# A causal attention pipeline with squares two steps later, evictions first in a step, and a lag of three steps

**Profile.** The page is one execution under the profiler, slowest core; times in us unless marked ns, Lnnn a source line. Parts: engine busy times, 40 slices in busy tenths (PEclk is TensorE's granted clock), DMA queues, the critical chain, the costliest instruction groups (busy, mean ns, idle before and its releaser), DMA issues.

```text
span 4364.1 us, 57364 instructions; the slowest of 8 cores (4335.7 to 4364.1 us)
## 1 busy us (share of the span) xinstructions
PE 4116.5 (94%) x19634; PEld 1894.7 (43%) x19634; DVE 1153.2 (26%) x2021; ACT 939.0 (22%) x1702; POOL 121.1 (3%) x232
## 2 busy tenths in 40 slices
PE   3689989899878999999999999999999999999999
PEld 1244444444433444444444444444444444444444
DVE  3346656566654111111111111111110000000000
ACT  2235555555554111111111111111110000000000
POOL 0000000000000000000000000000000000000000
PEclk9899999999999999999999999999999999999999
DMA  6142242322222434433443443444336776667763
GB/s 167 58 80 54 50 85 66 71 66 58 60 53 67 113 82 105 96 92 90 105 89 92 95 105 83 99 96 88 93 93 206 248 231 208 224 198 248 231 189 115
DMA packets 237299, 507.34 MB, mean 116 GB/s; under 512 B 18912, under 2 KB 101088, under 8 KB 232160
## 3 DMA queue, kind: packets, MB, share of 16 engines
q0 software_dynamic: 31040, 134.23, 17.5%
q1 hardware_dynamic: 118944, 201.66, 13.9%
q10 hardware_dynamic: 87040, 167.79, 12.3%
HBM read 545.56 MB, written 100.66 MB: 148 GB/s over the span
## 4 chain that ended last, share of the span: by engine, by line
PE 83%; issue 5%; ACT 4%; DVE 4%; DMA 3%; ACTq 0%; DVEq 0%; SPq 0%; POOL 0%; POOLq 0%
PE pb L734 25%; PE pb L703 20%; PE pb L714 20%; PE pb L522 5%; PE pb L545 4%; ACT at L1037 2%; DMA w<-wkq 2%; PE pb L620 2%; PE pb L603 1%; PE pb L690 1%; PE pb L724 1%; DMA xt<-x 1%; PE pb L504 1%; DVE ln_stats L794 1%; DMA whi<-wkq 1%
## 5 line engine op out<-in xcount | busy, mean ns | idle before, releaser
L734 PE MATMUL pb<-wring,u_sl 128*128 128x512 bf16 x5120 | 1107.2, 379 | 3.2 <-DVE foldst L952 3.2
L703 PE MATMUL pb<-xnT,w1sl 128*128 128x512 bf16 x4096 | 927.3, 379 | 0.0
L714 PE MATMUL pb<-xnT,w3sl 128*128 128x512 bf16 x4096 | 925.8, 379 | 0.0
L734 PEld LDWEIGHTS pb<-wring,u_sl 128*128 128x128 bf16 x5120 | 501.3, 98 | 609.0 <-issue 6.5
L703 PEld LDWEIGHTS pb<-xnT,w1sl 128*128 128x128 bf16 x4096 | 401.0, 98 | 483.6 <-issue 1.4
L714 PEld LDWEIGHTS pb<-xnT,w3sl 128*128 128x128 bf16 x4096 | 400.8, 98 | 483.3
L948 DVE TENSOR_TENSOR hidst<-silust,pb 128x512 bf16<-128x512 f32 x256 | 176.1, 688 | 1546.9 <-ACT silust L1086 1544.3
L522 PE MATMUL pb<-xnT,whi 128*128 128x512 bf16 x2048 | 526.9, 387 | 2.8 <-ACT xnT L982 2.8
L1090 ACT ACTIVATE ust<-pb 128x512 bf16<-128x512 f32 x256 | 152.9, 597 | 1602.1 <-PE pb L690 1602.1
L1037 ACT ACTIVATE at<-pb,rstdk 128x512 bf16<-128x512 f32 (+3 forms) x640 | 385.4, 619 | 200.7 <-PE pb L603 171.6
L880 DVE TENSOR_TENSOR acc<-acc,at 128x512 f32<-128x512 f32 (+3 forms) x512 | 304.9, 595 | 211.2 <-ACT at L1037 162.8
(11 more groups left out here) (79 smaller groups left out, 1558.3 us busy)
## 6 DMA issues: line engine op xcount, KB each, us to landing
wring<-wcat ACTq DMA_DIRECT2D x320, 512.0 KB, 5.2
w<-wkq SPq DMA_DIRECT2D x64, 512.0 KB, 4.0
w1sl<-w POOLq DMA_DIRECT2D x64, 512.0 KB, 5.7
w3sl<-w POOLq DMA_DIRECT2D x64, 512.0 KB, 8.0
w2f<-w2p POOLq DMA_DIRECT2D x64, 512.0 KB, 10.0
u_scr<-ust SPq DMA_DIRECT2D x256, 128.0 KB, 3.2
wcat<-foldst SPq DMA_DIRECT2D x128, 256.0 KB, 3.7
u_sl<-u_scr SPq DMA_DIRECT2D x32, 1024.0 KB, 7.7
```

The lines of the kernel that those rows point to most:

```text
L703: mm = pe.matmul(ps_g[cb][:], w1sl[bb][:, dc * 128:(dc + 1) * 128], xnT[:, dc * T + tc * 512: dc * T + tc * 512 + 512], start=(dc == 0), s ...
L714: mm = pe.matmul(ps_u3[cb][:], w3sl[bb][:, dc * 128:(dc + 1) * 128], xnT[:, dc * T + tc * 512: dc * T + tc * 512 + 512], start=(dc == 0), ...
L734: return pe.matmul(ps_d[i][:], u_sl[:, kb * 512 + ttl * 128: kb * 512 + ttl * 128 + 128], wring[n % NWR][:, (kb % 2) * 1024 + dd5 * 512: ( ...
```

**Timings so far.**

- time, median of 3: 4367.66 us (lowest 4366.67)
- the profiled execution's own time; its span: 4365.62 us; 4364.1 us
- spans of the 8 cores: 4335.7 to 4364.1 us
- TensorE matmul busy: 4116.5 us (94%)
- VectorE, ScalarE busy: 1153.2 us (26%), 939.0 us (22%)
- the chain that ended last, by engine: PE 83%, issue 5%, ACT 4%, DVE 4%, DMA 3%

**Computes.**

```python
xn = layernorm(x)                                   # x: [8, 2048, 2048] f32
# attention, 16 heads of 128
q, k, v = xn @ Wq.T, xn @ Wk.T, xn @ Wv.T           # split into heads
q, k = (layernorm(y * gamma + beta) for y in (q, k))
attn = tril((q * 128 ** -0.5) @ k.T) ** 2           # squares in place of a softmax
o = (attn @ v) / (attn.sum(-1, keepdims=True) + 1e-5)
y_attn = o @ Wo.T
# feed-forward
hidden = fwht(silu(xn @ W1.T) * (xn @ W3.T))        # Walsh-Hadamard over 8192
out = x + y_attn + hidden @ W2.T
```

**Modification.** ScalarE squares the tile of CENTRES[s] in step s+2 in place of step s, behind that step's weights. The key statistics, which read the squares, come at step s+3 in place of s+2. VectorE puts its eviction of the centred tile ahead of the step's masks and sums; it stood behind them and behind the output's scaling. The values are weighted 3 steps after the scores in place of 2, with 5 `at` tiles in place of 4; the share-out of projection units over the steps is worked out with the new lag.

```diff
-LAG = 2
+LAG = 3
+SQ_LAG = 2
...
         _s = max(_e + 2, _ce + 1)
         CENTRES.setdefault(_s, []).append((_p + 1) * 8 + _i)
         if _i == 3:
-            KEY_STATS[_s + 2] = _p + 1
+            KEY_STATS[_s + SQ_LAG + 1] = _p + 1
...
-    NAT = 4
+    NAT = 5
...
     def dve_step(dve, S):
         p, t = divmod(S, NST)
+        for n in CENTRES.get(S, ()):
+            dve_centre(dve, n)
         if S < ALL:
             dve_weights(dve, S)
         if S - 1 in ZSUMS:
             dve_out(dve, ZSUMS[S - 1])
-        for n in CENTRES.get(S, ()):
-            dve_centre(dve, n)
...
     def act_step(act, S):
         if S < ALL:
             act_weights(act, S)
-        for n in CENTRES.get(S, ()):
+        for n in CENTRES.get(S - SQ_LAG, ()):
             act_centre(act, n)
```

**After the run.** The edit saved 1.7% of the run time.

The kernel with the change takes 4293.41 and 4291.7 us, and the kernel before 4360.31 to 4372.81 us: the ratio is 0.9831, with a 95% interval of 0.9814 to 0.9847, or some 74 us less.

A forecast was written before the change was run, and what follows sets the result against it. TensorE was taken to bound attention's steps, so only its gaps could be won: 18 + 6 + 12 + 3 + 5 = 44 us, with nothing added in work. Predicted 4325 us, between 4302 and 4358.

The forecast's parts named there:

- The mechanism: Attention: ScalarE idles 129.3 + 114.3 us at squares until VectorE evicts; TensorE waits behind it; this idle time should mostly go.
- the waits for ScalarE: TensorE's waits in attention for `ych`, for `at` and before the key statistics: 18, 6 and 12 us to be won.
- the work of TensorE: Attention: nothing added in work, so the change can win only TensorE's gaps.
- 18 us for `ych`: TensorE's waits in attention for the `ych` evictions: 18 of 23.5 us to be won.
- 6 for the scores' `at` tiles: TensorE's waits in attention for `at`: 6 of 8.8 us to be won.
- 12 before the key statistics: Attention: 12 of 18.5 us to be won; about 0.4 us of each of 14 waits should stay.
- the clock: Attention, granted clock 0.98: some few us may come as gaps go, set against waits that only move.
- the waits for masked tiles: TensorE's five waits in attention, 21.8 us, too long for one more step of lag (some 1.6 us): 5 us won.
- the waits for `corrb`: TensorE's waits in attention, 16.5 us, hang on VectorE's order, which changes little: 3 us won.
- The way to end slower: VectorE's eviction, now first, waits for a centring: 0.3 us for each of some 120 tiles, nothing else won, 4405 us.

**Why the gain was forecast too small.**

The main cause: before, VectorE evicted a centred tile behind a step's masks, sums and output scaling, and ScalarE stood in its program order at the square of that tile, 274.2 us in all, with the next scores and projection tiles behind it that TensorE needed. Moving VectorE's eviction to the front of the step, and nothing else, gave a ratio of 0.9832 (0.981 to 0.9854), the same as the whole change with 0.9831. Moving only the square two steps later also gave nearly all (4296.29 to 4301.95 us, against 4361.9 and 4369.06 us before). The longer lag alone gave 0.9982. So two of the three parts mend the same wait, each by itself, and the third is worth some 8 us alone and was not needed beside the other two (4295.35 and 4298.67 us without it). The Trainium skill says that ScalarE's and VectorE's queues are strictly first in, first out ("TensorE: Matmul & The Clock Gate", section "Architectural detail: the array is 16× 32×32, not 1× 128×128"); the trace agrees: ScalarE sat idle for 2.22 us at one square and then took two scores tiles at a stroke.

The forecast was 4325 us, between 4302 and 4358, with 44 us won; 74 us came, and 4291.7 us lies below the range. The mechanism was right; two terms were sized wrongly, the waits for ScalarE and the work of TensorE, which was taken not to change. Point by point:

- The forecast's mechanism was that TensorE bounds the steps, and that ScalarE's idle time at the squares should mostly go, and with it the waits behind it. This was right: it is shown by the run with only the late square and by the run with only VectorE's earlier eviction.
- The sizes of these waits were taken too small. The forecast counted 18 us for `ych`, 6 for the scores' `at` tiles and 12 before the key statistics, 36 in all. Over the whole of attention they fell from 25.9 to 0.9, from 14.3 + 4.0 to 5.7, and from 19.5 to 1.7 us: 25.0 + 12.6 + 17.8 = 55.4 us, 19.4 us more. Of these, 8.9 us lay outside the window: the waits were read from 320 to 1330 us, but the scores run from 252.7 to 1367.1 us. Another 4.0 us were a second row of waits for `at` tiles in that window, which the forecast left out. The other 6.5 us are waits that were to stay and went: 14.8 us were to stay (at the key statistics about 0.4 us of each of 14, since the square is one step ahead of its reader), and 8.3 us stayed, 1.7 of them at the key statistics.
- The forecast had nothing added or taken in work, so that idle time was all that could be won. This step failed most plainly: TensorE's busy time fell by 19.5 us with the same matmuls. In the trace before, five matmuls in a row take 1.24 us and four 1.03, so one more adds 0.21, but one alone takes 0.38: about 0.17 us of each lies under the next one. After a wait that overlap is missing, so a wait costs some 0.17 us more than its idle row says. The waits of TensorE in attention fell from 131 to 53; 78 x 0.17 = 13 us is an estimate of this share. The Trainium skill says that matmul busy time is not a good measure of how close a kernel is to its roofline, because pipelined matmuls look smaller in the trace ("Perfetto Trace Analysis", section "Identifying the Most-Contended Engine"); the trace agrees that busy time is no fixed measure of the work, with 4116.5 against 4097.0 us for 19634 matmuls.
- The rest of the busy time is most likely the clock. The forecast expected a few us from it and set them against waits that would only move. In the stretches where the granted clock was 0.50, TensorE was busy for 84.07 us before and 69.22 us after; half of the difference, 7.4 us, is an estimate of what the higher level gave back. Only some 3 of these 7.4 us lie in attention, and the sum differs between executions: it was 69.04 us with only VectorE's earlier eviction and 89.08 us with only the late square. So this share is not shown to come from the change. The two estimates, 13 and 7.4 us, come to 20.4 us, near the 19.5 us measured.
- The forecast took 5 us off the waits for masked tiles by the longer lag. This was wrong. They fell from 35.2 to 14.4 us, but the wait for the first key block's eviction rose from 3.5 to 22.3 and that for the sums' low part from 1.4 to 5.9: 40.1 us in all before, 42.6 after, and 11.2 + 22.9 + 6.0 = 40.1 with the lag alone. The four longest of them (5 to 10 us each) begin, before, after and with the lag alone, while VectorE waits for a transfer of the f32 weights (`wlo <- w`, up to 12.5 us after the change), which no part of the change touches; the lag mostly chooses which of TensorE's instructions is caught.
- The forecast took 3 us off the waits for `corrb`, a correction tile that VectorE evicts from the same bank `ps_m`. They stayed: 17.3 and 17.8 us.
- The way to end slower was that VectorE, with its eviction first, waits for the centring and holds masks and sums back. That wait did appear, but it cost no time that can be seen: with the eviction first and nothing else changed VectorE waited 22.3 us for the centring of `ybk`, in 27 waits of at most 1.4 us, and the kernel was as fast as with the whole change.

The sum closes: 55.4 us, less 0.5 for `corrb` and 2.5 for VectorE's other waits, and 0.3 from the smaller rows, make the 52.7 us of idle time; with 19.5 us of busy time, 72.2 us. Against the forecast's 44 us that is 19.4 us more from ScalarE's waits, 19.5 us of busy time, and 10.7 us less from VectorE's waits, where 8 us were forecast and 2.7 us were lost; that last error hid a part of the other two.

**What to carry to other kernels.**

When an engine with spare time stands in program order at an instruction that waits, all behind it waits too; look for who makes it wait and whether that one is merely late in its own order, for moving one call there may do as much as deepening the pipeline. Parts of a change that mend the same wait don't add up, so try each alone. To price a wait of TensorE, take its idle time over the whole stage and add the overlap that each interruption loses, and check that a shorter wait hasn't come back under another line's name.

**What was not expected of the hardware.**

A long wait also costs clock, and a shorter one can. After the change one of VectorE's waits for a transfer left TensorE idle for 7.22 us before its matmul at 563.85 us; busy time by engine, with TensorE's granted clock in the third figure from the end, around it:

```profile
540.00:556.00 16.00, 15.11 (x77) 7.15 (x76) 6.50 (x13) 9.31 (x17) 0.00 (x0) 1.00 1.11 186
556.00:564.00 8.00, 0.78 (x4) 0.28 (x3) 3.73 (x7) 0.92 (x2) 0.00 (x0) 0.69 0.31 123
564.00:569.00 5.00, 5.00 (x14) 2.12 (x15) 1.95 (x4) 2.52 (x4) 0.00 (x0) 0.50 0.00 0
569.00:585.00 16.00, 15.97 (x90) 7.44 (x89) 10.35 (x19) 9.67 (x19) 0.00 (x0) 0.99 0.14 43
```

For 5 us after the gap TensorE is busy without a break and yet runs only 14 matmuls, at a clock of 0.50, the 1.2 GHz level; then it is back at 2.4 GHz. Of two shorter waits that the change removed, one was followed by the lower level and one was not. From 584 to 592 us before, with a wait of 0.97 us in it, the granted clock was 1.00; but after a wait of 2.24 us for the square that ended at 1164.53 us it was 0.50 from 1164.8 to 1168.2 us.
